# Result loads that wait for filled blocks, and reordered edges of the expert stages, in a macaron layer

### What does this kernel compute?

```python
x = x + 0.5 * ffn(layernorm(x))       # pass 0
x = x + attention(layernorm(x))
x = x + 0.5 * ffn(layernorm(x))       # pass 1, same weights

def ffn(x):                           # 2048 tokens of 512, 16 experts, 2 per token
    scores = softmax(x @ router_w + router_b) + router_bias
    # 2 of 4 groups of experts, then the 2 best experts in them: gate
    for w1, b1, w2, b2, w3, b3, ge in experts:
        y += ge[:, None] * ((silu(x @ w1 + b1) * (x @ w2 + b2)) @ w3 + b3)
    z = silu(x @ sw1 + sb1) * (x @ sw2 + sb2) @ sw3 + sb3     # the shared expert
    return y + z

def attention(x):                     # 4 sequences of 512, one head of 128
    q, k, v = split(x @ Wqkv + bqkv)
    return softmax(q @ k.T / sqrt(128)) @ v @ Wo + bo
```

### What does the change do?

- The four tiles of the first group are loaded with a transfer each, and their statistics wait tile by tile.
- After the expert numbers VectorE works out, for each of the four ring slots, how many scatters of filled blocks it will see (`lim`). The loads of results wait for those numbers; a few of them (5 tiles in pass 0, 3 in pass 1) are issued on them alone, the others still wait for all scatters. The places of loaded results are chosen anew, and the last pass has nine of them.
- The first gather is issued after the first half of the shared hidden product, and the row transposes and copies of blocks 0 and 1 stand among the last down products of the shared expert.
- TensorE waits for the gate and up weights before block 0, and for all pieces only at the third step. Of the last twelve low parts six stand ahead of block 0 and the rest among the first blocks, the last two high parts after ScalarE's first block.
- The bias of the values is no longer added in each attention group: its product with the output matrix is added once to the output bias, between blocks and combining.
- In pass 0 the statistics of the first attention group are finished for three tiles and then for the fourth, and its normalized rows have four slots in place of two.
- The stores of the output move from ScalarE's queue to SP, each between the loads, and tiles of the last group wait for the shared addition one by one.

```diff
-        PIECES = [..., [0, 0, 0, 0, 3, 3, 2, 2]]
+        PIECES = [..., [0, 0, 0, 2, 2, 2, 2, 0]]
+        AFTER_BLOCK = 2
...
-        XN_AT = [j % 7 if j < NT else j % 2 for j in range(GT * (len(LN_ORDER) - 1))] + [0, 1, 6, 7]
+        XN_AT = [j % 7 for j in range(NT)] + [0, 1, 6, 7] + [j % 2 for j in range(NT + GT, GT * (len(LN_ORDER) - 1))] + [0, 1, 6, 7]
...
-        YIN_AT = [0, 1, 2, 3, 6, 7, 4, 5] + [0, 1, 6, 7] * 2 + [2, 6, 7, 8, 9, 10, 11, 12] * 2
+        LAST = [10, 11, 13, 2, 6, 7, 8, 9, 12]
+        YIN_AT = [0, 1, 3, 4, 5, 6, 7, 0] + [1, 6, 7, 0] * 2 + [LAST[n % len(LAST)] for n in range(NT)]
+        BESIDE_BLOCKS = [5, 3]
...
 @block.sync
                 if m == 0:
+                    sp.wait_ge(lim_s, l + 1)
+                    used = [sp.value_load(lim[0:1, l * RING + s:l * RING + s + 1], min_val=..., max_val=...) for s in range(RING)]
+                    for s in range(RING):
+                        sp.wait_ge(put_s[s], used[s])
+                    sp.wait_ge(zadd_s, NT * l + GT * BEFORE[l])
+                if m == BESIDE_BLOCKS[l]:
                     for s in range(RING):
                         sp.wait_ge(put_s[s], ring_base(l + 1, s))
-                    sp.wait_ge(zadd_s, NT * l + GT * BEFORE[l])
...
-            sp.dma_start(x[:, 0:GT, :], xv[:, 0:GT, :]).then_inc(x_s[0], 16)
+            for i in range(GT):
+                sp.dma_start(x[:, i, :], xv[:, i, :]).then_inc(x0_s[i], 16)
...
-            for l in range(2):
-                for t in range(NT):
-                    load_results(l, t)
+            for m in range(NT):
+                load_results(0, m)
+            for m in range(len(LAST)):
+                load_results(1, m)
+            for m, t in enumerate(TILES[1]):
+                sp.wait_ge(comb_s, NT + m + 1)
+                sp.dma_start(out[t * P:(t + 1) * P, :], x[:, t, :]).then_inc(out_s, 16)
+                if m + len(LAST) < NT:
+                    load_results(1, m + len(LAST))
...
 @block.gpsimd, shared_part
-                if early:
-                    rows_ready(l)
+                    if early and f == 0:
+                        rows_ready(l)
+                        gather(l, 0)
                 for i in range(GT):
-                    if early:
-                        gather(l, i)
+                    if early and i + 1 < RING:
+                        gather(l, i + 1)
...
 @block.scalar, shared_part
+                    if u == l * G + BEFORE[l] - 1 and i >= GT - 2:
+                        block_copy_T(l, i - (GT - 2))
 experts
-                for b in range(AHEAD - 1):
-                    block_copy_T(l, b)
                 for b in range(NB):
                     block_act(l, b)
+                    if l == 0 and b == 0:
+                        high_parts(SMALL + NP - AFTER_BLOCK, AFTER_BLOCK)
...
 @block.tensor, shared_part
+                    if u == l * G + BEFORE[l] - 1 and f == SF - 1 and i >= GT - 2:
+                        pe.wait_ge(index_s, l + 1)
+                        block_T(l, i - (GT - 2))
 experts
-                pe.wait_ge(index_s, l + 1)
-                for b in range(AHEAD - 1):
-                    block_T(l, b)
                 if l == 0:
-                    pe.wait_ge(wlo_s, SMALL + NP)
+                    pe.wait_ge(wlo_s, SMALL + KC * E * 2 * FI // PIECE)
...
+                    if l == 0 and b == 2:
+                        pe.wait_ge(wlo_s, SMALL + NP)
 qkv
-                    ins = pe.matmul(bank[5][:, i * P:(i + 1) * P], sel_bv[:, :], b12[:, 0:HD], start=False, stop=True)
 after experts(0)
+            pe.matmul(bank[2][:, :], keep[:, C_BQKV + 2:C_BQKV + 3].to_broadcast([P, P]), wo, start=True, stop=True).then_inc(bv_s, 1)
...
 @block.vector, route_index
+                used, of_slot = work[:, 1344:1344 + NBP], work[:, 1408:1408 + RING]
+                settle(ve.tensor_scalar(used, kc(C_B, NBP), end[:, E - 1:E], 16.0, ALU.is_lt, ALU.mult))
+                settle(ve.tensor_reduce(of_slot, used.rearrange("p (a s) -> p s a", s=RING), AX.X, ALU.add))
+                most = RING - 1
+                ve.tensor_scalar(lim[0:1, l * RING:l * RING + most], of_slot[0:1, 0:most], float(ring_base(l, 0)), None, ALU.add)
+                ve.tensor_scalar(lim[0:1, l * RING + most:(l + 1) * RING], ..., float(ring_base(l, most)), None, ALU.add).then_inc(lim_s, 1)
 experts
-                for b in range(AHEAD - 1):
-                    block_low(l, b)
+                if l == 0:
+                    low_parts(rest, 6)
+                block_low(l, 0)
+                if l == 0:
+                    low_parts(rest + 6, 2)
+                block_low(l, 1)
                 for b in range(NB + 2):
...
+                    if l == 0 and b < 2:
+                        low_parts(rest + 8 + 2 * b, 2)
 after experts(0)
-            low_parts(SMALL + CUTS[3], NP - CUTS[3])
             experts(0)
-            for i in range(GT):
-                combine(0, i)
-                tile_stats("a", 0, i)
-            group_stats("a", 0)
+            ve.wait_ge(bo_in_s, 16)
+            ve.wait_ge(bv_s, 1)
+            ve.tensor_tensor(bo[:, :], bank[2][:, :], bo[:, :], ALU.add).then_inc(bva_s, 1)
+            for tiles, ready in ((range(GT - 1), var3_s), (range(GT - 1, GT), var_s)):
+                for i in tiles:
+                    combine(0, i)
+                    tile_stats("a", 0, i)
+                ...
```

More of the change, by code:

```diff
@@ L82, in macaron_kernel @@
         sel_sb3 = sb("sel_sb3", [P, P], BF16)
-        sel_bv = sb("sel_bv", [P, P], BF16)
         eoh = sb("eoh", [P, NBP], BF16)
@@ L87, in macaron_kernel @@
         eid = sb("eid", [1, NBP + 4], I32)
+        lim = sb("lim", [1, 2 * RING], I32)
         gidx = sb("gidx", [P, NBP], U32)
@@ L114, in macaron_kernel @@
         NP = len(flat)
-        PIECES = [[0, 0, 4, 0, 2, 2, 2, 2], [2, 2, 2, 2, 2, 2, 2, 2], [2, 2, 2, 2, 1, 1, 0, 0], [0, 0, 0, 0, 3, 3, 2, 2]]
+        PIECES = [[0, 0, 4, 0, 2, 2, 2, 2], [2, 2, 2, 2, 2, 2, 2, 2], [2, 2, 2, 2, 1, 1, 0, 0], [0, 0, 0, 2, 2, 2, 2, 0]]
+        AFTER_BLOCK = 2
         CUTS = [0, 12, 28, 36, NP]
@@ L162, in macaron_kernel @@
         keep_in_s, once_s, rw_s, x_s = sem("keep_loaded"), sem("once_loaded"), sem("rw_loaded"), [sem(f"x_loaded{g}") for g in range(G)]
+        x0_s = [sem(f"x_tile_loaded{i}") for i in range(GT)]
         sw12_s, sw3_s, w12_s, w3_s = sem("sw12_loaded"), sem("sw3_loaded"), [sem(f"w12_loaded{n}") for n in range(8)], sem("w3_loaded")
@@ L165, in macaron_kernel @@
         bo_s = sem("attn_bias_added")
+        var3_s, rstd3_s = sem("variance_of_three_ready"), sem("rstd_of_three_ready")
+        bv_s, bva_s = sem("value_bias_projected"), sem("value_bias_added")
         consts_s = sem("consts_ready")
@@ L197, in macaron_kernel @@
         put_s = [sem(f"scattered{s}") for s in range(RING)]
+        lim_s = sem("scatter_counts_ready")
         gT_s, gTc_s = sem("block_transposed"), sem("block_transposed_copied")
@@ L290, in macaron_kernel @@
         places += [xT[:, n, :, :].rearrange("p c n -> p (c n)")[:, h * 1024:(h + 1) * 1024] for n in range(3) for h in range(2)]
-        places += [work[:, n * 1024:(n + 1) * 1024] for n in range(3)]
+        places += [work[:, n * 1024:(n + 1) * 1024] for n in range(3)] + [xn[:, :, :].rearrange("p s n -> p (s n)")]
         yin = [a.rearrange("p (k n) -> p k n", k=TOPK) for a in places]
-        YIN_AT = [0, 1, 2, 3, 6, 7, 4, 5] + [0, 1, 6, 7] * 2 + [2, 6, 7, 8, 9, 10, 11, 12] * 2
+        LAST = [10, 11, 13, 2, 6, 7, 8, 9, 12]
+        YIN_AT = [0, 1, 3, 4, 5, 6, 7, 0] + [1, 6, 7, 0] * 2 + [LAST[n % len(LAST)] for n in range(NT)]
+        BESIDE_BLOCKS = [5, 3]
+        FULL = TOPK * T // P
         yin_s = [sem(f"results_loaded{n}") for n in range(len(yin))]
@@ L304, in load_results @@
                 if m == 0:
+                    sp.wait_ge(lim_s, l + 1)
+                    used = [sp.value_load(lim[0:1, l * RING + s:l * RING + s + 1], min_val=ring_base(l, s) + 16 * (FULL // RING),
+                                          max_val=ring_base(l + 1, s)) for s in range(RING)]
+                    for s in range(RING):
+                        sp.wait_ge(put_s[s], used[s])
+                    sp.wait_ge(zadd_s, NT * l + GT * BEFORE[l])
+                if m == BESIDE_BLOCKS[l]:
                     for s in range(RING):
                         sp.wait_ge(put_s[s], ring_base(l + 1, s))
-                    sp.wait_ge(zadd_s, NT * l + GT * BEFORE[l])
                 before = [m for m in range(n) if YIN_AT[m] == YIN_AT[n]]
@@ L337, in _ @@
             sp.dma_start(xn[:, :, :].rearrange("p s n -> p (s n)"), w3_in[:, E * D - 2 * PIECE:]).then_inc(w3_s, 16)
-            sp.wait_ge(eid_s, 1)
+            sp.wait_ge(lim_s, 1)
             sp.dma_start(wqkv, wqkv_in).then_inc(attw_s, 16)
             sp.dma_start(wo, wo_in).then_inc(attw_s, 16)
-            for l in range(2):
-                for t in range(NT):
-                    load_results(l, t)
+            for m in range(NT):
```

(80 more changed lines are left out.)

### What did one profiled run look like?

One profiled execution on the slowest core, in us unless ns is written; L12 is line 12 of the kernel. 1 busy time (PEld: TensorE's weight loads), 2 busy tenths in 40 slices (PEclk: granted clock), 3 DMA queues, 4 the chain that ended last, 5 costly groups with the idle time before them and its releaser, 6 DMA issues.

```text
span 665.6 us, 11142 instructions
## 1 busy us (share of the span) xinstructions
PE 553.4 (83%) x3716; PEld 368.1 (55%) x3716; DVE 479.8 (72%) x1013; ACT 229.7 (35%) x457; POOL 322.7 (48%) x296
## 2 busy tenths in 40 slices
PE   1586787849999999809779999989979999999970
PEld 1243333327777777505538576544457777777520
DVE  3889899767777777659887653739927777777498
ACT  1335665253333233103515252443332333332120
POOL 0364354566777776402240303035487777776360
PEclk9988997969999999958998999999989999999985
DMA  9875700144454521083300000110036355420099
GB/s 326 308 288 203 299 1 1 46 113 154 147 170 145 179 97 33 2 315 96 95 32 33 33 33 4 61 65 0 1 94 192 135 176 158 153 96 17 17 389 352
DMA packets 35554, 84.15 MB, mean 126 GB/s; under 512 B 8618, under 2 KB 8746, under 8 KB 34352
## 3 DMA queue, kind: packets, MB, share of 16 engines
q0 software_dynamic: 15040, 33.60, 15.9%
q1 hardware_dynamic: 13408, 37.13, 15.4%
q10 hardware_dynamic: 7056, 12.74, 5.0%
HBM read 61.92 MB, written 37.22 MB: 149 GB/s over the span
## 4 chain that ended last, share of the span: by engine, by line
PE 58%; DVE 26%; issue 6%; ACT 3%; DMA 3%; POOL 3%; ACTq 0%; DVEq 0%; POOLq 0%; SPq 0%
PE bank L641 13%; PE bank L875 6%; PE bank L876 6%; PE bank L879 6%; PE bank L856 6%; DVE x L966 4%; DVE w L983 4%; DVE x L964 4%; PE bank L894 3%; DVE st L992 3%; PE bank L775 2%; PE bank L817 2%; PE bank L809 2%; PE bank L782 2%; PE bank L650 2%
## 5 line engine op out<-in xcount | busy, mean ns | idle before, releaser
L382 POOL DMA_INDIRECT y_d<-xT,sidx x94 | 95.1, 1012 | 59.2 <-DVE xT L1238 54.5
L376 POOL DMA_INDIRECT work<-xn_d,gidx x94 | 97.6, 1038 | 32.1 <-issue 26.3
L875 PE MATMUL bank<-w,xT 128*128 x376 | 88.8, 276 | 0.0
L876 PE MATMUL bank<-w,xT 128*128 x376 | 88.7, 276 | 0.0
L569 ACT ACTIVATE xT<-bank 128x128 f32<-128x128 f32 x94 | 26.1, 278 | 169.8 <-PE bank L879 169.8
L351 POOL TENSOR_TENSOR rstd<-veps,mhalf 128x4 f32<-128x4 f32 x12 | 13.4, 1120 | 145.7 <-DVE veps L1001 145.7
L641 PE MATMUL bank<-xT,sw 128*128 128x512 f16 x336 | 79.0, 393 | 4.4 <-ACT shared L494 2.2
L1217 DVE TENSOR_TENSOR xT<-xT,bank 128x128 f32<-128x128 f32 x94 | 27.1, 288 | 76.1 <-ACT xT L569 76.1
L641 PE MATMUL bank<-w,work 128*128 x282 | 76.2, 379 | 0.0
L1229 DVE TENSOR_TENSOR xT<-bank,xT 128x512 f16<-128x512 f32 x94 | 63.9, 681 | 10.4 <-ACT xT L575 10.4
L1238 DVE COPY xT<-bank 128x512 f32<-128x512 f32 x94 | 64.0, 681 | 0.9 <-PE bank L641 0.9
(11 more groups left out here) (183 smaller groups left out, 1106.8 us busy)
## 6 DMA issues: line engine op xcount, KB each, us to landing
xT<-y_d SPq DMA_DIRECT2D x16, 512.0 KB, 6.6
w<-w_in SPq DMA_DIRECT2D x7, 1024.0 KB, 6.8
xn_d<-xn ACTq DMA_DIRECT2D x20, 256.0 KB, 2.0
work<-y_d SPq DMA_DIRECT2D x10, 512.0 KB, 7.1
x<-x_in SPq DMA_DIRECT2D x4, 1024.0 KB, 12.7
out<-x ACTq DMA_DIRECT2D x16, 256.0 KB, 5.4
w<-w_in SPq DMA_DIRECT2D x1, 3584.0 KB, 11.7
xn_d<-work ACTq DMA_DIRECT2D x12, 256.0 KB, 2.3
```

The costliest lines, as they stand in the source:

```text
L376: pool.indirect_dma_start(xg[:, s, :], None, xn_d[l][:, :], bass.IndirectOffsetOnAxis(ap=gidx[:, b:b + 1], axis=0), bounds_check=last_toke ...
L382: pool.indirect_dma_start(y_d[l][:, :], bass.IndirectOffsetOnAxis(ap=sidx[:, b:b + 1], axis=0), yo[:, s, :], None, bounds_check=last_resul ...
L875: pe.matmul(o, xgT[:, r, c, 0, :], weights(c, 0), start=False, stop=False)
L876: pe.matmul(o, xgT[:, r, c, 0, :], weights(c, 1), start=False, stop=False)
```

### What were the times without the change?

| | |
|---|---|
| median of three executions | 670.03 us |
| the profiled execution, and its span | 667.51 us, 665.6 us |
| busy TensorE / VectorE / GpSimd / ScalarE | 553.4 / 479.8 / 322.7 / 229.7 us |
| mean granted clock of TensorE | 0.943 |
| chain that ended last | PE 58%, DVE 26%, issue 6%, ACT 3%, DMA 3%, POOL 3% |
| blocks of pass 0, of pass 1 | about 147 to 278 us, 492 to 627 us |

### What happened to the run time?

Faster: a run takes 2.8% less time than it did.

The changed kernel took 650.11 us, the median of four executions (649.12 to 651.63), against 669.82 us of the kernel before (666.78 to 670.28). The ratio is 0.9717 with a 95% interval of 0.9681 to 0.9753. Measured a second time, beside new executions of the kernel before, it took 648.86 us against 668.67 us: 0.970 (0.9675 to 0.9725). So some 19.7 us are gone. The forecast was 651 us, in a range of 645 to 657.

The account below looks back on a forecast made before the run. Blocks keep TensorE full, so movable time lies at their edges and the kernel's two ends, the last set by bytes. 1.5 + 4.5 + 2.3 + 7 + 5 = 20.3 us, from 670.0 to about 650; with queue losses 651, range 645 to 657.

Parts of the forecast that it names:

- Gap after the blocks of pass 0: Last copy to first combine: loads awaiting filled blocks alone land early, about 1 us of bias product stays, 5.6 us go.
- statistics and slots: After the first blocks: statistics of three tiles ahead and two more slots of normalized rows give 1.4 us.
- First blocks of pass 0: TensorE's 6.80 us wait for weight pieces: six fewer stand ahead but return between the first blocks; 4.5 us gained.
- Start: Kernel start: with a transfer per tile, three statistics hide behind the loading, about 1.5 us.
- Edge of pass 1: Second pass, where the second row transpose waits 1.94 us for its gather: earlier first gather and copy bring about 2.3 us.
- End: Kernel end, set by bytes: three of sixteen loads move into the quiet blocks and stores begin earlier, 5 us.

### Why was the prediction right?

The main cause of the measured gain is that the loads of results no longer wait for the empty blocks at the end of each pass. With that wait put back alone, and everything else of the change kept, the kernel took 659.47 us in place of 650.11: 9.4 of the 19.7 us. By the profiles 5.8 us of it lie between the blocks of pass 0 and the first combine, and 3.4 at the end of pass 1. The rest are smaller steps at the edges. Of these only the earlier rows of pass 1 were taken out by a run; the terms of the start, of the first blocks, of the statistics and of the attention are read from one pair of profiles.

- **Gap after the blocks of pass 0, forecast 5.6 us and 1.4 more for statistics and slots: right.** The last blocks gather and scatter nothing (the DMA moved 2 GB/s from 256 to 264 us before the change), so five tiles could be loaded beside them: the first load moved from 284.18 to 248.79 us. From the start of the last copy to that of the first combine it now takes 1.54 us in place of 7.42, of which 0.85 are the new bias product and its addition; with the wait for all blocks put back, 7.30. The statistics and slots brought 1.0 us.
- **First blocks of pass 0, forecast 4.5 us: nearly right, 3.8 in the profile.** TensorE no longer stands 6.80 us for the last weight pieces, but waits 3.12 us for the copy of the second block, since ScalarE's program has two weight pieces ahead of it, and these wait 3.04 us for VectorE's. That returned pieces would be squeezed in on VectorE was counted; that ScalarE would hold the copy back behind them was not. No run took this part alone.
- **Start, forecast 1.5 us: undersized, 2.3.** Hiding three statistics was counted; that four transfers also land earlier than one was not: the last statistics end at 6.93 us in place of 9.26, and the fourth tile's began at about 6.2 us, where the single transfer was waited for until 6.79.
- **Attention: left out of the sum, 1.2 us.** Sixteen bias products, 231 ns each on TensorE, were taken out of the four attention groups. That the 1.2 us of this stretch come from them is argued and not shown.
- **Edge of pass 1, forecast 2.3 us: oversized.** The step that failed is that the earlier first gather and copy carry through to the end of the blocks. TensorE starts the blocks of pass 1 with 2.7 us more of a lead than at the end of the attention, but then overtakes the gathers and waits 1.4 to 2.0 us (four profiles) for the fifth, which stands behind two shared additions on GpSimd. With the first gather, row transposes and copies of pass 1 put back late the kernel was 1.8 us slower (650.67 against 648.86 on one chip); by the profiles the blocks of pass 1 end 0.9 to 1.8 us earlier with early rows where the clock stays, and 0.5 to 0.7 later in the one execution where it fell to half after the wait. With the fifth gather issued ahead of the additions the wait was gone, the blocks ended 2.6 us earlier by the profiles, and the kernel took 647.67 us, which is below the changed kernel but not clear of the noise. So the forecast 2.3 us can be had; the order on GpSimd kept part of them back.
- **End, forecast 5 us: the reason was wrong, and the size with it.** I held that bytes set the end, and that three loads of sixteen moved ahead, with stores that begin earlier, take their bytes off it. With half of the stores left out, 2.1 MB or 5.2 us at 405 GB/s, the kernel took 649.68 us, the same within the noise. Before the change, too, VectorE was busy for 9.75 of the 10 us from 650 to 660, in which the DMA ran at 406 GB/s, and waited for no load. VectorE's chain sets the end: 13 tiles at 1.45 us, and seven operations that took 1.63 to 1.75 us in place of 0.75. Three tiles combined ahead are 4.4 us (3 x 1.45), of which 3.4 arrived; 0.6 of the rest is that the first tile not combined ahead starts 7.78 us after the last copy of a block, where the first one of all had started 7.21 us after it. With the loads waiting for all blocks but the stores on the new queue, the whole stretch from the last copy to the last combine took 36.71 us as before, so the queue brought nothing.

Summed by the profiles the terms are 2.3 + 3.8 + 5.9 + 1.0 + 1.2 - 0.7 + 3.4 = 16.9 us. The forecast of 20.3 us was 3.4 higher: 3.0 too much at the edge of pass 1, 1.6 at the end, 0.7 at the first blocks and 0.1 at the gap, less 0.8 at the start and 1.2 in the attention. The medians are 19.7 us apart and not 16.9, since the profiled execution of before is 2.3 us under its median and that of after, in which the clock fell, 0.7 us over; where these 2.3 us lie no trace shows. So the largest term was right for the right reason, but that the sum came so near is in part luck: of 5.4 us counted too much at four places, 2.0 were made up by the start and the attention, and most of the rest by the distance between the profiled executions and the medians.

### What carries over to other kernels?

Where a loop runs a fixed number of blocks and data fills fewer, the last ones are free time for what comes after: let the consumer wait for the filled ones, by a count worked out at run time. When a stage is made to start earlier, follow the supply of its second to fifth items as well as the first; here GpSimd's order took back 0.9 to 1.8 us of a lead of 2.7, and all of it in the one profile where the clock fell. A DMA at 400 GB/s is no proof that bytes set the end: look at whether the engine behind it is ever idle, waiting for a load.

### What did the runs show of the hardware?

VectorE's combine takes 0.75 us alone, and in the last stretch of the changed kernel seven of them took 1.63 to 1.75 us. Each of the seven began while a GpSimd operation between two SBUF tiles was under way (GpSimd's three additions here, and two of the combines that met them):

```profile
631.61 4.62 POOL L392 TENSOR_TENSOR x<-x,work 128x512 f32<-128x512 f32 x3 [0.39 <-ACT work L551]
631.69 1.75 DVE L992 SCALAR_TENSOR_TENSOR x<-work,gates,x 128x512 f32<-128x512 f32 x1
...
635.04 1.74 DVE L992 SCALAR_TENSOR_TENSOR x<-work,gates,x 128x512 f32<-128x512 f32 x1
636.82 0.75 DVE L994 SCALAR_TENSOR_TENSOR x<-work,gates,x 128x512 f32<-128x512 f32 x1
```

Combines that were already running when GpSimd's operation began kept their 0.75 us: one from 623.88 us, GpSimd's from 624.08, and one from 626.34, GpSimd's from 626.49. The same number of slow ones stands in the kernel before (1.52 to 1.75 us). At the same 405 GB/s from 636 to 640 us, when GpSimd was busy for 0.23 us in all, they took 0.75 us, so it is not the transfers. The Trainium skill, "SBUF — State Buffer", section "SBUF: two separate sides", says that VectorE and GpSimd lock a shared pair of ports for a whole instruction and the other blocks; the trace agrees, with 0.9 to 1.0 us more for each combine that came second, though no run took GpSimd's work away.

The same wait did not always cost the clock. After 2.03 us of waiting the clock stood at 0.50 for a stretch, after 1.99 us in another execution of the same kernel it stayed at 1.00, and with late rows it fell once in two profiles. The Trainium skill, "TensorE: Matmul & The Clock Gate", section "What's actually happening", says that the clock is gated by how busy the engine has lately been, and the rows agree as far as each of these falls stands behind a wait of TensorE (2.03 us, and 1.67 with late rows); why one wait cost the clock and the next did not stays open.

A gather or scatter of an empty block still holds GpSimd for 0.98 to 1.03 us, while the DMA moves 2 GB/s (256 to 264 us of the kernel before).
